# Scattering edge rows into a table sorted by relation: no bounds check, other dealing of the scoring work

## What was changed

The scatters into `slot_rows` have no bounds check any more. The padding edges, which had an index beyond the table that the check dropped, now have a row of their own: the table has 392 more rows, and one more VectorE operation for each part limits a column's indices to the column's row there. The assumed costs are 2.9 for a score unit (2.6) and 1.1 for a pick unit (1.35), and the budget is 32 in steps before 24 and 40 from there (31). By them step 25 gets 13 score units, step 26 9 score and 12 pick units, step 27 16 pick units, and step 28 the 22 score and 28 pick units of the last part; before, these were 2 picks and 10 scores, 11 scores, 1 score and 21 picks, and 7 more picks in step 28. SyncE now issues the first three tile loads of step s ahead of the feature loads of step s + 2, which wait for the scatters of step s; before, they came after them.

```diff
--- before.py
+++ after.py
@@ -124,7 +124,7 @@
         xd_t = nc.dram_tensor("x_of_destination", (EPAD, D), F32).ap()
         a_t = nc.dram_tensor("layer_input_of_destination", (EPAD, D), F32).ap()
         x1d_t = nc.dram_tensor("x1_of_destination", (EPAD, D), F32).ap()
-        slot_t = nc.dram_tensor("slot_rows", (P * KS, RW), F32).ap()
+        slot_t = nc.dram_tensor("slot_rows", (P * KS + KE, RW), F32).ap()
 
         ident = sb("ident", [P, P])
         upper = sb("upper", [P, P])
@@ -421,10 +421,10 @@
 
             runs, room = [[] for _ in range(GE + 1)], 0.0
             left = [(k, kind, cost, n) for k in range(PARTS)
-                    for kind, cost, n in (("score", 2.6, PART_TILES[k] // RG), ("pick", 1.35, (PART_COLS[k][1] - PART_COLS[k][0]) // 2))]
+                    for kind, cost, n in (("score", 2.9, PART_TILES[k] // RG), ("pick", 1.1, (PART_COLS[k][1] - PART_COLS[k][0]) // 2))]
             at = 0
             for s in range(GE + 1):
-                room = 31.0
+                room = 32.0 if s < PART_STEPS[-2] else 40.0
                 while left and s > PART_STEPS[left[0][0] + 1] or left and s == GE:
                     k, kind, cost, n = left[0]
                     take = min(n - at, max(int(room / cost), 0)) if s < GE else n - at
@@ -788,7 +788,9 @@
                 os.do(ts(lanes_i, pos_i, P - 1, None, ALU.bitwise_and))
                 os.do(ts(pos_i, pos_i, 7, None, ALU.logical_shift_right))
                 os.do(stt(out=slot_row[:, lo:hi], in0=lanes_i, scalar=float(KS), in1=pos_i, op0=ALU.mult, op1=ALU.add))
-                os.did(ts(slot_row[:, lo:hi], slot_row[:, lo:hi], float(t0), None, ALU.add))
+                os.do(ts(slot_row[:, lo:hi], slot_row[:, lo:hi], float(t0), None, ALU.add))
+                os.did(stt(out=slot_row[:, lo:hi], in0=tile_no[:, 0:hi - lo], scalar=float(P * KS + lo), in1=slot_row[:, lo:hi],
+                           op0=ALU.add, op1=ALU.min))
                 at_step[f"slot rows {k}"] = os.n
                 os.did(v.tensor_copy(tile_of[:, lo:hi], pos_i))
                 os.did(v.tensor_copy(relf[:, lo:hi], lanes_i))
@@ -1195,7 +1197,7 @@
                         load(node_block(out, b, lo, hi), qout[lo:hi, b % 2], q_out[b % 2])
 
 
-            lanes = slot_t.rearrange("(l s) w -> l (s w)", l=P)
+            lanes = slot_t[0:P * KS, :].rearrange("(l s) w -> l (s w)", l=P)
             sp.wait_ge(filled, 7)
             for g in range(OWN_EARLY):
                 for k in range(g * ZN // OWN_EARLY, (g + 1) * ZN // OWN_EARLY):
@@ -1285,7 +1287,7 @@
             relations = relw.rearrange("r d e -> d r e")
             load(rel_sb[0:D, :, 0:D], relations, loaded)
             load(rel_sb[D:P, :, D:P], relations, loaded)
-            slots = slot_t.rearrange("(l s) w -> l s w", l=P)
+            slots = slot_t[0:P * KS, :].rearrange("(l s) w -> l s w", l=P)
 
             def load_slots(j):
                 after(sp, rel["z"], j - SB + 1)
@@ -1302,17 +1304,16 @@
                             load_slots(PART_TILE0[k] // RG + j)
 
             for s in range(GE):
-                if s > 0:
-                    load_tiles(s - 1, True)
                 if s + 1 < GE:
                     load_hd(s + 1)
                 if s > 0:
                     load_tiles(s - 1, False)
+                load_tiles(s, True)
                 if s + 2 < GE:
                     load_features(s + 2)
-            for s in (GE - 1, GE):
-                load_tiles(s, True)
-                load_tiles(s, False)
+            load_tiles(GE - 1, False)
+            load_tiles(GE, True)
+            load_tiles(GE, False)
 
 
             def load_f(g):
@@ -1344,6 +1345,10 @@
                                         in_=of, in_offset=None, bounds_check=bound,
                                         oob_is_err=False).then_inc(signal, 16)
 
+            def scatter_all(table, idx, of, signal):
+                pool.indirect_dma_start(out=table[:, :], out_offset=bass.IndirectOffsetOnAxis(ap=idx, axis=0),
+                                        in_=of, in_offset=None).then_inc(signal, 16)
+
             def gather(to, table, idx, signal):
                 pool.indirect_dma_start(out=to, out_offset=None, in_=table[:, :],
                                         in_offset=bass.IndirectOffsetOnAxis(ap=idx, axis=0)).then_inc(signal, 16)
@@ -1356,8 +1361,8 @@
                 pool.memset(pause[:], 0.0).then_inc(consts, 1)
                 pool.wait_ge(consts, next(rests))
 
-            def scatter_slowly(table, idx, of, bound, signal):
-                scatter(table, idx, of, bound, signal)
+            def scatter_slowly(table, idx, of, signal):
+                scatter_all(table, idx, of, signal)
                 pool.memset(pause[:], 0.0).then_inc(consts, 1)
                 pool.wait_ge(consts, next(rests))
 
@@ -1424,8 +1429,8 @@
                 pool.wait_ge(C["hf"], s + 1)
                 for k in range(GT):
                     t = g * GT + k
-                    (scatter_slowly if s > PART_STEPS[1] else scatter)(slot_t, slot_row[:, t:t + 1], perm[:, q, k, :],
-                                                                       P * KS - 1, c_sent[q])
+                    (scatter_slowly if s > PART_STEPS[1] else scatter_all)(slot_t, slot_row[:, t:t + 1], perm[:, q, k, :],
+                                                                           c_sent[q])
 
             for s in range(3):
                 get_neighbours(s)
```

## What the kernel has to compute

```python
h_proj = jnp.einsum('nd,rde->rne', h, relation_weight)
t_r = h_proj[etype, src]
h_r = h_proj[etype, dst]
att = jnp.sum(t_r * jnp.tanh(h_r + efeat), axis=-1)
...
att_exp = jnp.exp(att - seg_max[dst])
a = att_exp / denom[dst]
h_nb = jax.ops.segment_sum(h[src] * a[:, None], dst, num_segments=N)
out = jax.nn.leaky_relu((h + h_nb) @ res_w1.T, NEG_SLOPE) + jax.nn.leaky_relu(h * h_nb @ res_w2.T, NEG_SLOPE)
```

## Where the time went without the edit

| what | value |
|---|---|
| median time, 3 runs | 4033.5 us (4032.55 to 4057.6) |
| the profiled execution: its own time, its span | 4044.76 us, 4043.0 us |
| busy GpSimd / VectorE / TensorE / ScalarE | 2830.5 / 2549.4 / 1968.6 / 1865.5 us |
| indirect transfers into `slot_rows` | 392, 396.5 us busy, 282.1 us idle before them |
| first and last start of these | 2047.1 us, 3244.1 us |
| chain that ended last: GpSimd / issue / ScalarE / TensorE / VectorE | 38 / 16 / 11 / 10 / 7% of the span |

### Its profile

One profiled execution on the slowest core, in us unless ns is written; L12 is line 12 of the kernel. 1 busy time (PEld: TensorE's weight loads), 2 busy tenths in 40 slices (PEclk: granted clock), 3 DMA queues, 4 the chain that ended last, 5 costly groups with the idle time before them and its releaser, 6 DMA issues.

```text
span 4043.0 us, 42919 instructions
## 1 busy us (share of the span) xinstructions
PE 1968.6 (49%) x10767; PEld 1528.2 (38%) x10767; DVE 2549.4 (63%) x5153; ACT 1865.5 (46%) x5179; POOL 2830.5 (70%) x4049
## 2 busy tenths in 40 slices
PE   5719996576666322222100005524545475766663
PEld 2206664455545312222100004413434454665553
DVE  9957775777777489999732215754866456443442
ACT  0018884667667477778310013102212113887773
POOL 8888884888885488888577776666666400877787
PEclk9959997555555555555555557657656666666666
DMA  6667874444544366666422225325334331221220
GB/s 228 232 252 251 266 261 154 138 154 159 158 141 148 104 196 211 206 207 203 118 61 79 67 82 150 91 58 146 101 97 128 113 89 47 70 58 55 61 61 21
DMA packets 261704, 547.95 MB, mean 136 GB/s; under 512 B 107792, under 2 KB 119930, under 8 KB 261462
## 3 DMA queue, kind: packets, MB, share of 16 engines
q1 hardware_dynamic: 179702, 445.68, 33.0%
q0 software_dynamic: 81760, 99.52, 9.9%
HBM read 275.18 MB, written 273.83 MB: 136 GB/s over the span
## 4 chain that ended last, share of the span: by engine, by line
POOL 38%; issue 16%; ACT 11%; PE 10%; DVE 7%; DMA 3%; POOLq 0%; SPq 0%; DVEq 0%; ACTq 0%
POOL arena L1348 19%; POOL result L1343 9%; POOL slot_rows L1343 8%; ACT work L1519 3%; ACT work L1530 3%; PE banks L1879 2%; DMA work<-slot_rows 2%; PE banks L1846 2%; POOL pause L1356 2%; PE banks L1947 1%; ACT arena L1590 1%; PE banks L2027 1%; ACT work L1753 1%; PE banks L1871 1%; ACT work L1762 1%
## 5 line engine op out<-in xcount | busy, mean ns | idle before, releaser
L1343 POOL DMA_INDIRECT result<-work,outi x392 | 474.8, 1211 | 315.4 <-DVE work L1050 193.8
L1343 POOL DMA_INDIRECT slot_rows<-work,dsafe x392 | 396.5, 1011 | 282.1 <-POOL pause L1361 186.1
L1348 POOL DMA_INDIRECT work<-in_x,dsafe x392 | 439.1, 1120 | 112.6 <-POOL pause L1356 104.9
L1348 POOL DMA_INDIRECT arena<-g_by_node_and_edge,m_idx x392 | 433.5, 1106 | 116.1 <-POOL pause L1356 108.2
L1348 POOL DMA_INDIRECT arena<-h_by_node_and_edge,m_idx x392 | 406.0, 1036 | 111.5 <-POOL pause L1356 59.9
L1348 POOL DMA_INDIRECT arena<-input_and_place_by_node,src_i x252 | 302.6, 1201 | 74.9 <-POOL pause L1356 73.0
L1838 PE MATMUL banks<-ident,work 128*128 128x128 f32 x392 | 101.7, 411 | 462.5 <-ACT arena L1501 410.2
L1933 PE MATMUL banks<-ident,work 128*128 128x128 f32 x556 | 123.6, 366 | 388.5 <-DMA work<-slot_rows 277.4
L1530 ACT ACTIVATE work<-work,q_stat 128x64 f32<-128x64 f32 x784 | 264.7, 428 | 1.0 <-DVE q_stat L624 0.9
L1519 ACT ACTIVATE work<-work,q_stat 128x64 f32<-128x64 f32 x784 | 260.2, 338 | 0.0
L1838 PEld LDWEIGHTS banks<-ident,work 128*128 128x128 f32 x392 | 70.2, 217 | 484.9 <-issue 426.9
(11 more groups left out here) (338 smaller groups left out, 6910.3 us busy)
## 6 DMA issues: line engine op xcount, KB each, us to landing
slot_rows<-work SPq DMA_DIRECT2D x64, 834.0 KB
work<-slot_rows SPq DMA_DIRECT2D x139, 384.0 KB, 3.4
input_and_place_by_node<-arena SPq DMA_DIRECT2D x49, 528.0 KB, 3.0
g_by_node_and_edge<-arena SPq DMA_DIRECT2D x49, 512.0 KB
arena<-x_of_destination SPq DMA_DIRECT2D x56, 448.0 KB, 5.1
work<-g_by_node_and_edge SPq DMA_DIRECT2D x49, 512.0 KB, 3.7
h_by_node_and_edge<-work SPq DMA_DIRECT2D x49, 512.0 KB, 2.7
work<-h_by_node_and_edge SPq DMA_DIRECT2D x56, 448.0 KB, 4.0
```

What stands on the lines that cost most here:

```text
L1343: pool.indirect_dma_start(out=table[:, :], out_offset=bass.IndirectOffsetOnAxis(ap=idx, axis=0), in_=of, in_offset=None, bounds_check=boun ...
L1348: pool.indirect_dma_start(out=to, out_offset=None, in_=table[:, :], in_offset=bass.IndirectOffsetOnAxis(ap=idx, axis=0)).then_inc(signal, 16)
```

## On the chip

The kernel now needs 2.5% less time.

The changed kernel took 3938.1 us (median of 4 runs, 3928.0 to 3946.2) against 4033.4 us. The ratio is 0.9748, with a 95% interval of 0.9704 to 0.9793: about 95 us less. The profiled execution after has a span of 3926.3 us, against 4043.0 us.

The account below looks back on a forecast made before the run. The prediction took GpSimd's gathers and scatters to pace scoring up to about 3030 us, then the scoring work. From 4033 us, 136 less 45, plus 8, plus about 25, is 124 us off: 3910 us, between 3860 and 3985 us.

Parts of the forecast that it names:

- That a bound costs 0.51 us only behind a wait: GpSimd's slot scatters: preparing the bound takes 0.51 us, which a wait exposes and free issue hides.
- 136 us off GpSimd (266 paused scatters at 0.51 us): GpSimd in 19 scoring steps: 266 paused scatters lose 0.51 us each, 136 us in all; 126 others lose nothing.
- 45 us of it lost because VectorE holds the steps that also sort, at perhaps 44 us: Scoring steps with sorting: VectorE holds them at perhaps 44 us, so about a third of the 136 us is not realised.
- 25 us from the earlier tile loads: SyncE's tile loads: issuing them earlier takes away waits, worth about 25 us.
- a wait of 23 us: Issue wait at 3155 us, to be taken away by earlier tile loads, part of it filled by the work itself.
- 8 us from the 7 picks taken out of the last step: Last scoring step: 7 picks fewer, at about 1.1 us a pick, give 8 us.
- the sum 136 - 45 + 8 + 25 = 124 us: Whole kernel: paused scatters, less VectorE's hold, plus picks taken out and earlier loads, gain 124 us.
- The strongest case for the other side: Gap belongs to scatters, not their bound; held feature loads delay scatters 3 us in 19 steps: about 4080 us; slower 0.04.

## Looking back

### Why the prediction held, and which steps of it were off

The measured 3938 us lies inside 3860 to 3985 us, on the forecast side, and 28 us above the forecast 3910 us. The 95 us gained come from the bounds check: with it taken off alone, the kernel went from 4040.6 to 3938.1 us (ratio 0.9752), and with it put back alone into the changed kernel it took 4029.8 us (ratio 0.9984).

A step of the scoring stage has 14 gathers and 14 scatters on GpSimd, and on VectorE a scan, whose rows GpSimd scatters, and then the units of scoring work (scores and picks) that the dealing books under the step. A paused scatter is one that is followed by a small memset and a wait for it.

- **That a bound costs 0.51 us only behind a wait: right.** The gap before a paused scatter fell from 0.78 to 0.28 us. With a bound and without the waits it was 0.30 us in the same steps, and with a bound that drops nothing it was 0.78 us again. The Trainium skill, "Advanced Engine Details and Errata", section "Sequencer Loop", says that other instructions for an engine can be read and queued while control instructions execute. No run here shows what the sequencer does. What the traces show is one more instruction for each bounded scatter: the whole changed kernel has 42,532 instructions, and 42,924 with the bound put back alone, 392 more for 392 scatters. What that instruction is, the profile does not say. That it is done ahead of time while nothing has to be waited for, and not behind a wait, fits the gaps of 0.30 and 0.78 us, but is argued.
- **136 us off GpSimd (266 paused scatters at 0.51 us): right.** The gaps behind memsets fell by 129.7 us.
- **45 us of it lost because VectorE holds the steps that also sort, at perhaps 44 us: right in size, less so in place.** GpSimd's wait for ScalarE's copy of the scanned rows, which stand behind the scoring units in VectorE's program, grew by 47.0 us. Of that, 36.5 us lie in four steps (14, 15, 23 and 24, of 43.6 to 51.5 us) whose scan stands behind scoring with sorting between its units; the six other such steps were not held or hardly so. The rest lies in the last three steps, behind scoring alone. And in the last of them VectorE was busy for only 15.21 of the 44.45 us before its scan, with score units that waited for tile loads. The sum had no term for this.
- **25 us from the earlier tile loads: right in sign, about twice too large.** With the bound off and the old dealing they are worth 12.4 us (3938.1 to 3925.7 us, measured at two times; the ratios are 0.9752 and 0.9721 and their intervals overlap, the eight times do not). With the new dealing they are worth 17 us (3955.1 to 3938.1 us). I had summed a wait of 23 us as if nearly all of it could be had.
- **8 us from the 7 picks taken out of the last step: wrong.** The new dealing costs 12.0 us with the early tile loads (3925.7 without it, 3937.7 us with it, timed together) and 17.0 us with the old load order (3938.1 and 3955.1 us, timed together). The 7 picks did not stand behind the scatters' end as time that could be saved. VectorE was 41 to 43 us behind when the last scatter ended, in both kernels, and does the same units in the same order whatever step they are booked under. What the new dealing does change is how many units precede a scan. With scans now setting GpSimd's pace, more units ahead of them delay the last scatters: the last scan began 19.6 us later, of which about 7 us came with 29 picks in place of 22 ahead of the scan of step 15, and 11.3 us with 13 score units in place of 10 and 2 picks ahead of the scan of step 27.

So the sum 136 - 45 + 8 + 25 = 124 us should have been, by the runs, 102.5 us for the bound, 12.4 us for the loads, and 12.0 us back for the dealing: 102.9 us, against 95 us in the first comparison and 100.4 us when both kernels were timed again (4038.1 and 3937.7 us). Most of the 102.5 us can be seen in GpSimd's time for the slot scatters in the kernel with the bound alone taken off. Its idle time ahead of them fell by 101.1 us: 130.0 us less behind memsets (199.2 to 69.2 us), 40.7 us more for the scan (22.3 to 63.0 us) and 11.8 us less issue (60.7 to 48.9 us). Their busy time fell by another 10.2 us (396.5 to 386.3 us), and from the first scatter to the last it took 108.1 us less. The two smaller parts of the change cancel. With the old dealing kept, the kernel takes 3925.7 us.

The strongest case for the other side was that the 0.51 us belongs to scatters and not to their bound, and that feature loads held behind tile loads delay the scatters, at 4080 us. The gap went with the bound taken off alone and came back with the bound put back alone, which rules out the first half. As for the second, the kernel was 17 us slower with the old load order, so such a delay, if there is one, is outweighed.

### What to carry to other kernels

Compare like instructions in both surroundings, behind a wait and free: a gap that is 0.78 us in one and 0.30 us in the other points to preparation that the wait exposes, and either the preparation or the wait may go (here the waits were taken out only with the bound in place). Once the pacing engine is made faster, look for what it waits for next before dealing work anew: costs that were harmless under the old pace were not under the new one. Moving work out of the last step saves nothing while the engine that does it is behind by more than that work, and it costs when it is put ahead of what the pacing engine waits for.

### What the runs showed of the hardware that I had not expected

A bounds check on an indirect transfer shows in the gap ahead of it and hardly in its own duration: the median of a paused scatter is 0.98 us with it and without. The sum over all 392 was still some 10 us more (396.5 before, 386.1 us in the changed kernel); 13 of the 266 paused scatters before took over 1.2 us, and 2 of those after. Why is open. The Trainium skill, "DMA: Bandwidth & Descriptors", section "Latency and other measured facts", gives about 1 us for the software path's first byte and puts it down to the emission on GpSimd. The 0.98 us for which a scatter keeps GpSimd busy is of that size; the time to a first byte is shown by no run here.

Two profiled executions of the same changed kernel differ in TensorE's clock in the last part. From 3180 to 3240 us, in windows of first the one and then the other (us, then each engine's busy us, granted clock, DMA share, GB/s):

```profile
3180.00:3240.00 60.00, 39.90 (x243) 32.45 (x241) 22.66 (x58) 19.95 (x42) 0.00 (x0) 0.91 0.44 125
```

```profile
3180.00:3240.00 60.00, 43.53 (x242) 38.16 (x240) 23.44 (x75) 15.87 (x34) 0.00 (x0) 0.72 0.37 101
```

The first was mostly at the upper level (2.4 GHz), the second for some half of the time at the lower one (1.2 GHz); 6.3 us later in the second, where the same work lies, the clock is 0.75. In the 70 us before 3180 us TensorE was busy for 48.91 and 48.26 us at a clock of 0.64 and 0.65. From the last part's first tile to its last pick took 101.3 us (3178.85 to 3280.10 us) in the one and 107.3 us (3185.15 to 3292.50 us) in the other. The kernel before took 107.5 us for it (3288.53 to 3396.04 us) at a clock of 0.75. So I put about 6 us of the 116.7 us by which the two profiled spans before and after differ down to the clock, which is why the medians and not the profiled spans are compared here.
